# Layer 2 attention: one transposing transfer of 2048 columns per unit in place of two of 1024

## What was changed

The two transfers of a unit become one, issued when both pieces of exp are written. Its completion is counted by one semaphore for each buffer in place of two; those who wait for it wait once.

```diff
-            turned = [[st.sem(f"turned{p}{j}") for j in range(2)] for p in range(TURNS_OUT)]
+            turned = [st.sem(f"turned{p}") for p in range(TURNS_OUT)]
...
                             sp.wait_ge(o_made, m - TURNS_OUT + 1)
-                        for j in range(2):
-                            sp.wait_ge(exp_made, L2_PIECES * m + j + 1)
-                            sp.dma_start_transpose(rT[:, p, j * L2_SPAN:(j + 1) * L2_SPAN, :], r[:, p, half(j)]).then_inc(turned[p][j], 16)
+                        sp.wait_ge(exp_made, L2_PIECES * (m + 1))
+                        sp.dma_start_transpose(rT[:, p], r[:, p, :]).then_inc(turned[p], 16)
...
-                        for j in range(2):
-                            pe.wait_ge(turned[m % TURNS_OUT][j], 16 * (m // TURNS_OUT + 1))
+                        pe.wait_ge(turned[m % TURNS_OUT], 16 * (m // TURNS_OUT + 1))
...
-                            for j in range(2):
-                                act.wait_ge(turned[m % TURNS_OUT][j], 16 * (m // TURNS_OUT))
+                            act.wait_ge(turned[m % TURNS_OUT], 16 * (m // TURNS_OUT))
```

## What the kernel has to compute

```python
q = jnp.transpose(q * scale, (0, 2, 1, 3))      # 16 heads of 16
q = _fq_sym(q, axis=-1)                         # rounded to 8 bits
k = _fq_sym(k, axis=-1)
v = _fq_sym(v, axis=2)
attn = jnp.einsum('bhqd,bhkd->bhqk', q, k)
attn = jax.nn.softmax(attn.astype(jnp.float32), axis=-1)
attn = _fq_unsigned(attn, axis=-1)              # rounded to 0..255 of the row's largest
out = jnp.einsum('bhqk,bhkd->bhqd', attn, v)
```

## The kernel as it stood

| | |
|---|---|
| median of 3 runs | 625.68 us (625.14 to 628.47) |
| the profiled execution, its own time | 629.28 us |
| span of its slowest core | 627.4 us (all cores: 610.1 to 627.4) |
| stage of the change: first exp to last mix | 410.9 to about 508.7 us |
| share of the span, all stages | PE 81%, DVE 69%, ACT 55%, POOL 15% |
| mean granted TensorE clock of the slowest core | 0.861 |

### One profiled run, no edit

The page is one execution under the profiler, slowest core; times in us unless marked ns, Lnnn a source line. Parts: engine busy times, 40 slices in busy tenths (PEclk is TensorE's granted clock), DMA queues, the critical chain, the costliest instruction groups (busy, mean ns, idle before and its releaser), DMA issues. The chain is left out here.

```text
span 627.4 us, 9667 instructions; the slowest of 8 cores (610.1 to 627.4 us)
## 1 busy us (share of the span) xinstructions
PE 506.3 (81%) x3132; PEld 366.1 (58%) x3132; DVE 434.1 (69%) x1135; ACT 343.9 (55%) x779; POOL 95.3 (15%) x140
## 2 busy tenths in 40 slices
PE   0799999998799999989996868888877744677733
PEld 0588888886458888878884456423333231445512
DVE  4577777776349898889965635598988716674265
ACT  3577777775266159445553424488887812442321
POOL 1121122220112123313222251000000000100000
PEclk9899999997999999989998959955765855797975
DMA  8602222280384899987941083069999933000000
GB/s 225 229 2 85 101 86 99 87 268 0 87 259 112 186 245 231 192 249 188 255 110 34 0 269 74 1 125 181 184 174 166 179 70 76 1 1 1 0 2 17
DMA packets 130658, 76.05 MB, mean 121 GB/s; under 512 B 100560, under 2 KB 126256, under 8 KB 129456
## 3 DMA queue, kind: packets, MB, share of 16 engines
q1 hardware_dynamic: 130608, 75.44, 51.2%
HBM read 51.57 MB, written 0.26 MB: 83 GB/s over the span
## 5 line engine op out<-in xcount | busy, mean ns | idle before, releaser
L2141 DVE TENSOR_REDUCE l2x_top<-l2x_ps_find 128x1 f32<-128x512 f32 x128 | 82.5, 681 | 11.0 <-PE l2x_ps_find L2093 10.6
L2130 ACT ACTIVATE l2x_r<-l2x_ps_exp,l2x_shift,l2x_q_scale 128x1024 int16<-128x1024 f32 x64 | 76.4, 1201 | 14.5 <-PE l2x_ps_exp L2093 14.1
L2093 PE MATMUL l2x_ps_find<-KT,l2x_QT 64*128 64x512 bf16 x128 | 59.4, 560 | 3.1 <-DVE l2x_top L2141 1.8
L319 PE MATMUL l0x_ps<-l0x_w_buf,l0x_xs 128*128 128x256 f32 (+1 forms) x256 | 50.5, 341 | 8.9 <-ACT l0x_xs L448 7.0
L1170 POOL TENSOR_TENSOR l0f_half<-l0f_half,l0f_share 128x256 f32<-128x256 f32 x44 | 40.2, 919 | 108.9 <-ACT l0f_half L1162 78.7
L1131 PE MATMUL l0f_ps_g<-HT,l0f_up 128*128 128x256 f32 (+1 forms) x188 | 49.2, 385 | 4.6 <-ACT l0f_half L1162 3.2
L2093 PE MATMUL l2x_ps_exp<-KT,l2x_QT 64*128 64x512 bf16 x128 | 51.7, 567 | 1.2 <-ACT l2x_r L2130 1.1
L319 PEld LDWEIGHTS l0x_ps<-l0x_w_buf,l0x_xs 128*128 128x128 f32 x256 | 40.8, 197 | 15.2 <-issue 5.7
L1131 PE MATMUL l0f_ps_u<-HT,l0f_up 128*128 128x256 f32 (+1 forms) x188 | 49.2, 385 | 0.1
L1143 PE MATMUL l0f_ps_y<-l0f_down,l0f_hid 128*128 128x256 f32 (+1 forms) x188 | 47.9, 380 | 0.0
L299 POOL TENSOR_TENSOR l0x_rstd<-l0x_var,minus_half 128x3 f32<-128x3 f32 x32 | 27.2, 850 | 108.4 <-DVE l0x_var L464 108.4
(11 more groups left out here) (467 smaller groups left out, 1066.9 us busy)
## 6 DMA issues: line engine op xcount, KB each, us to landing
l0f_up<-in_l0f_up SPq DMA_DIRECT2D x23, 512.0 KB, 6.0
l0x_w_buf<-in_l_w SPq DMA_DIRECT2D x8, 1024.0 KB, 6.8
l0f_down<-in_l0f_down SPq DMA_DIRECT2D x23, 256.0 KB, 6.7
l0x_p_buf<-in_l_p SPq DMA_DIRECT2D x8, 512.0 KB, 8.2
l3x_wo<-in_l3x_o SPq DMA_DIRECT2D x1, 2048.0 KB, 16.2
CT<-in_ctxT SPq DMA_DIRECT2D x1, 1792.0 KB, 21.2
l1f_up<-in_l1f_upT SPq DMA_DIRECT2D x1, 1024.0 KB, 10.5
l1f_up<-in_l1f_gateT SPq DMA_DIRECT2D x1, 1024.0 KB, 13.9
```

Of the source, the lines that this page charges most:

```text
L319: ins = mm(ps_ab[:, att, j:j + cnt, :], xs[:, LIN.index(lin), k, tile(m)], w[:, k, s0:s0 + cnt, :], start=(k == 0), stop=(k == KD - 1))
L2093: return nc.tensor.matmul(bank, QT[rows, h, n * P:(n + 1) * P], KT[rows, h, first:first + L2_BANK], start=True, stop=True)
L2130: nc.scalar.activation(r[:, m % TURNS_OUT, half(k)], scores, ACT.Exp, scale=q_scale[:, n, h:h + 1], bias=shift[:, p:p + 1], accum_out=sums ...
L2141: nc.vector.tensor_reduce(top[:, p, i:i + 1], ps_find[:, at % L2_FIND_BANKS, :], AX.X, ALU.max).then_inc(topped, 1)
```

## A guess before measuring

The prediction took a loop over three buffers (exp, transfer, mix, scores, later exps) as the bound. +4.3 us for later landings, +1.3 for the last unit and -1 for fewer issues gave +4.6 on 625.68: 630.0 us, between 621 and 638.

## Measured

Slower: a run takes 0.78% more time than it did.

| | before | with one transfer a unit |
|---|---|---|
| median of 19 runs each, same chip | 627.75 us | 632.39 us |
| ratio | | 1.0078, 95% interval 1.0051 to 1.0104 |
| first exp to last landing (the stage), mean of the 8 cores | 96.5 us | 101.6 us |
| pace, us a unit, mean of the 8 cores | 2.90 | 3.05 |
| end of a unit's exps to its last landing, mean | 4.54 us | 5.00 us |

The kernel is slower by 0.78%, 4.9 us of 627.75. The ratio is that of the fast runs alone, without those in which cores showed a lower granted clock and took longer, so it is not exactly the quotient of the two medians. In the profiles the attention of layer 2 is longer by 5.1 us. (The last four rows are worked out from the traces: starts, ends and landings of each unit, averaged over all cores. Pace is the distance from the end of the first unit's exps to the end of the last one's, over 31.

What follows compares the result with a forecast made beforehand.

Steps and rivals of the forecast that it cites:

- A loop over three buffers sets the pace: Attention stage: no engine is full; exp, transfer, mix, scores and the exps three units later set the pace.
- Without queueing the loop would allow 2.45 us a unit: Loop over three buffers: (3.3 landing + 4.05 rest) / 3 = 2.45 us a unit, 2.88 with one transfer.
- the step of 0.43 us: Loop, where the mix waits: a landing 1.3 us later, over three buffers, adds 0.43 us a unit.
- A whole transfer lands 4.6 us after its issue: Transposing transfer, unqueued: the last column lands 1.3 us later, 4.6 us in place of 3.3.
- The issue of 2048 columns takes twice 1.296 us: Transfer issue: assumed that 2048 columns take twice the 1.296 us of 1024.
- 1.3 / 3 us in each of the 20 units where the mix waits: Mixes waiting for the transfer, 20 of 32 units: 0.43 us each, 8.7 us slower in all.
- Half of it comes back: Of the 8.7 us about half returns, since a queued transfer ends no later for being whole: +4.3 us left.
- Fewer issues give back 1 us: Transfer issues: 32 fewer may save 1 us, an estimate.
- The last unit's landing adds 1.3 us: End of the stage: the last unit has nothing to hide its longer landing, +1.3 us.
- The strongest other side: Saturated queue: 0.25 us fixed cost a transfer, 8 us saved, end at 619 us; faster by over 0.5% had chance 0.24.

## Review

### Why the prediction was right in its sum, and which steps missed

**The main cause of the measured outcome is the later start of a unit's first half in a loop over three buffers.** The loop is: the exps of a unit, their transposing transfer, the mix that reads it, and behind that mix on TensorE the scores and exps of the unit three later. The transfer of 1024 columns that used to run beside the second exp now runs behind it, as half of one of 2048. By means over the 8 cores a unit's last data land 5.00 us after its exps in place of 4.54, and a third of these 0.46 us, 0.15, is added to every unit: the pace went from 2.90 to 3.05 us a unit. 0.15 x 31 = 4.6 us, and with the last landing the stage grew by 5.1 us, the kernel by 0.78% (4.9 us). With both transfers kept at 1024 columns and only started late, the kernel became slower by 1.59%; with the one transfer but four buffers and the mix a unit later, it became 0.72% faster than before.

The forecast was 630.0 us from 625.68, slower by 0.7%. Point by point:

- *A loop over three buffers sets the pace, not an engine or the queue.* Right: the mix started within 0.16 us of its landing in 204 of 256 units before and 188 after, and a fourth buffer cut the pace of the one-transfer kernel from 3.05 to 2.67 us. But the distance is small: with four buffers the two-transfer kernel stood at 2.82 us, so the old kernel at 2.90 was only 0.08 above what its queue could do. The 95.1% share of the DMA engines did not tell this, since this share passes 100% in some stretches. And the engine closest to its limit is not ScalarE, whose 2.39 us a unit the prediction names, but VectorE with 2.62.
- *Without queueing the loop would allow 2.45 us a unit, and 2.88 with the one transfer.* The form of the sum held; the step of 0.43 us was measured as 0.15.
- *A whole transfer lands 4.6 us after its issue, 1.3 later than half of one.* Right for the landing (4.6 us median against 3.3). But what counts in the loop is the time from the exps to the landing. Its least value went from 3.51 to 4.44 us, 0.93 later, since before, the second issue stood behind the first; its mean went from 4.54 to 5.00, 0.46 later.
- *The issue of 2048 columns takes twice 1.296 us.* Missed: 2.12 us by median in the kernel, and 2.48 against 2 x 1.34 us between landings in a row of transfers with nothing beside them.
- *1.3 / 3 us in each of the 20 units where the mix waits, 8.7 us.* Two sizes missed, and they cancelled: the least delay was 0.93 and not 1.3 us, and the pace is the mean of all 31 steps and not of 20. 0.93 / 3 x 31 is 9.6 us.
- *Half of it comes back, because a queued transfer ends no later for being whole: +4.3 us.* The size fits: of the 0.93 us 0.46 are left in the mean, and the pace cost 4.6 us. The estimate had no source, so that it fits is luck in part. Queueing alone does not give back as much: with two transfers started late, in the same form as before, the least delay grew by 1.13 us and the mean by 0.82, and the stage by 8.7 us. The rest comes from joining.
- *Fewer issues give back 1 us, an estimate.* Mis-sized: with the same late start, the joined transfer made the stage 3.6 us shorter than two (101.6 from 105.2), with landings 5.00 us behind the exps in place of 5.36. It shortens every landing in the loop and not only the queue's work. Part of these 3.6 us the prediction had counted in the step before.
- *The last unit's landing adds 1.3 us.* Mis-sized: 4.65 us against 4.07 behind the last exp, +0.58.
- *Taken together:* the prediction has costs of 8.7 + 1.3 = 10.0 us and credits of 5.3, the runs 8.7 us of stage for the late start (its last landing included) and 3.6 back for joining. Both are too high in the prediction, by 1.3 and 1.7 us, and so the sum of 4.6 us is near the 5.1 of the stage. That is luck in part.
- *The strongest other side: a fixed cost of 0.25 us a transfer, 8 us saved, 619 us.* The cost is real and near that size, 0.20 us; but it pays in full only where the queue sets the pace. With three buffers the loop did. With four, one transfer a unit had a pace 2.82 - 2.67 = 0.15 us shorter than two. The whole times agree in sign, 0.9928 and 0.9958 of the kernel before, but their intervals (0.9887 to 0.9969 and 0.9915 to 1.0000) overlap, so this rests on the traces.

The Trainium skill, "SBUF — State Buffer", section "The DMA setup-cost knee", has each transfer pay about 2 us that do not scale with bytes, and for DMA-bound transfers it advises joining them into the largest possible. By its fit, an estimate, the 262,144 bytes of one half would take 2.6 us and those of a whole 3.2 us. This case's traces have 3.32 and 4.41 us for lone transposing transfers, so the measured step of 1.09 us a half stands in place of the 0.6 of the fit. The advice held here where the queue was the limit (2.67 against 2.82 us a unit with four buffers); where the loop was, joining cost 0.15 us a unit. In a row of transfers the landings of 1024 columns came 1.34 us apart though each took 3.32 us, so most of a transfer's time lies beside the next one, while the start of a joined one waits for the last of its data.

What stays open: `r` lay in another place in both kernels with four buffers, and that move was not tried alone; nor were the fourth buffer and the later mix tried apart. The kernel with two late transfers was timed on another occasion than the changed kernel; the intervals of their ratios (1.0103 to 1.0215 and 1.0051 to 1.0104) meet, and the 3.6 us that joining gives back rest on the stage lengths of one trace each.

### What to carry to other kernels

Before two transfers are joined, ask whether the queue or a loop over buffers sets the pace. Look at how often the reader of a buffer starts in the moment of the landing, write the loop as (time from the data being ready to the landing + rest) / buffers, and compare that with the queue's rate in a row of transfers with nothing beside them. In a loop, a transfer that starts when its first half is ready can be worth more than a cheaper transfer (here 8.7 us of stage against 3.6). With one more buffer in the loop joining paid here (a pace of 2.67 us against 2.82). A DMA share of 95% does not tell the two apart, and it is not a share of a limit: the same view gave 111.4% inside the stage of another kernel here.

### What the runs showed of the hardware that was not expected

Every five to six units one landing is 1 to 3 us late, in every kernel here. ScalarE's longest wait in the stage was 1.9 to 3.5 us in the kernels with three buffers, and 1.0 to 2.0 us with one transfer and four. These are the stretches in which the instruction queue moves a packet; five such packets of q8 fall into the stage on every core. The DMA view of 472.6 to 479.6 us of the kernel after, where a landing came 6.8 us after its issue, and that of 483.7 to 488.3, where it took 4.4 us:

```profile
q1 hardware_dynamic: 3604, 0.91, 103.1%
q8 instruction: 1, 0.02, 1.5%
q14 instruction: 1, 0.01, 0.5%
```

```profile
q1 hardware_dynamic: 2654, 0.67, 77.1%
```

The q8 packets are of 16,384 bytes, and most take 0.9 to 1.3 us. Counted over all cores: of the kernel before, transfers with no q8 packet in flight beside them land after 3.32 us on average (409 of 512), the others after 4.49; of the kernel after, 4.46 (176 of 256) against 5.43. It is not that one part of such a transfer stays behind: a transfer raises its semaphore sixteen times, and in the kernel before the first of the sixteen came after 4.26 us in place of 3.13, the last after 4.49 in place of 3.32. No run here took the packets away, so this is what the traces show together, and not a tested cause.

The Trainium skill, "Runtime: NRT & Kernel Launch", section "Instruction fetch mechanics", says that an engine refills its instructions in blocks of 16 KiB through a DMA queue of its own, at a cost that is mostly hidden. The traces agree on the size; by the averages above a transfer beside such a block lands about 1 us later.
